# Four-layer graph network: grouped sort ranks, two-slot banks, an update on one engine, and four summing banks

## The edit

Four things are changed together. In the sort, four tiles make a group: eight one-hots are written one after another, the running count over the four tiles is one VectorE reduction over five strided inputs in place of four additions, TensorE adds the earlier tiles of the group by further matmuls (22 for a group in place of 12), and the row numbers are read off in halves of two tiles. In layer 1, two slots share a bank, four slots are copied out by one ScalarE instruction in place of four, and the contraction is spread over seven quads of eight. In layer 2's sums, 12 quads are loaded ahead in place of 8, six operand buffers stand in place of four, and four pairs of banks in place of two let the addition come four quads later, across the loop's turns too. In layer 2's update, all 38 products of a block are on VectorE.

```diff
@@ -60,6 +61,7 @@
 SLOTS_S = -(-((E + -(-N // G) * (P - 1)) // P) // (2 * BATCH_S)) * (2 * BATCH_S)
 PADS = -(-(NT * P - E) // P) + 1
 ROWS_D = (SLOTS_D + max(PADS, 6 * QUAD)) * P
+LEAD_C = 8
 PAIRS_S = -(-((E + NB * (PAIR * P - 1)) // (PAIR * P)) // 8) * 8
 ROWS_S = (PAIRS_S * PAIR + max(PADS, QUAD) + 1) * P
 
...
         node_s, loc_s = sb("node_s", [P, NT]), sb("loc_s", [P, NT])
         loc_d = sb("loc_d", [P, NT])
-        onehot = sb("onehot", [P, 4, BINS], F16)
-        before = sb("before", [P, 4, BINS], F16)
+        hots = sb("onehots_and_before", [P, 4, SETS + 1, BINS], F16)
         total = sb("total", [P, BINS])
         slots_i = sb("slots_i", [P, BINS], I32)
...
         cols_hot = [sb(f"cols_onehot{k}", [P, TPC, ROW], F16) for k in range(2)]
         table, row_of = sb("hist_table", [HI + 1, ROW]), sb("hist_row_of", [HI + 1, HI + 1, P])
-        counts = ctx.enter_context(nc.psum_tensor("hist_counts", [HI + 1, 512], F32))
-        hist = ctx.enter_context(nc.psum_tensor("hist", [P, 512], F32))
-        rank = ctx.enter_context(nc.psum_tensor("rank", [P, 4, 512], F32))
+        rank = ctx.enter_context(nc.psum_tensor("rank", [P, 2, SETS, 512], F32))
+        counts, hist = rank[0:HI + 1, 0, 0, :], rank[:, 0, 1, :]
         RS, RD = slice(0, ALL_S), slice(ALL_S, BINS)
 
         keys_in, keys_padded, keys_ready, dve_steps = sem("keys_in"), sem("keys_padded"), sem("keys_ready"), sem("dve_steps")
...
             attr_in = [sem2(f"attr_in{k}") for k in range(2)]
             rows_sent = [sem2(f"rows_sent{k}") for k in range(2)]
-            rows_built, hot, ranked, placed, pos_ready, pool_seen, sent = (
-                sem2("rows_built"), sem2("hot"), sem2("ranked"), sem2("placed"), sem2("pos_ready"), sem2("pool_seen"), sem2("sent"))
+            rows_built, hot, counted, ranked, placed, pos_ready, pool_seen, pe_seen, sent = (
+                sem2(n) for n in ("rows_built", "hot", "counted", "ranked", "placed", "pos_ready", "pool_seen", "pe_seen", "sent"))
...
@@ -469,40 +473,77 @@
 
                 @block.vector
                 def _(dve):
-                    dve.sem_inc(placed, 4)
-
-                    def chunk(c, k):
-                        for t in range(TPC + 2):
-                            if t < TPC:
-                                b, tile = t % 4, c * TPC + t
-                                nc.vector.tensor_scalar(onehot[:, b, RS], K["iota_h"][:, 0:ALL_S], key_s[:, bass.ds(tile, 1)], None, ALU.is_equal)
-                                nc.vector.tensor_scalar(onehot[:, b, RD], K["iota_h"][:, 0:ALL_D], key_d[:, bass.ds(tile, 1)], None, ALU.is_equal).then_inc(hot, 1)
-                                dve.wait_ge(hot, c * TPC + (t + 1))
-                                nc.vector.tensor_tensor(before[:, (t + 1) % 4, :], before[:, b, :], onehot[:, b, :], ALU.add)
-                            if t >= 2:
-                                r = t - 2
-                                b = r % 4
-                                dve.wait_ge(ranked, c * TPC + (r + 1))
-                                nc.vector.tensor_tensor_reduce(junk[:, b, RS], rank[:, b, RS], onehot[:, b, RS], 1.0, 0.0, ALU.mult, ALU.add, pos[:, k, 0, r:r + 1])
-                                nc.vector.tensor_tensor_reduce(junk[:, b, RD], rank[:, b, RD], onehot[:, b, RD], 1.0, 0.0, ALU.mult, ALU.add, pos[:, k, 1, r:r + 1]).then_inc(placed, 1)
-                        dve.wait_ge(sent, c + 1)
-                        dve.wait_ge(placed, c * TPC + (TPC + 4))
-                        nc.vector.tensor_copy(pos_i[:, k, :, :], pos[:, k, :, :]).then_inc(pos_ready, 1)
-
-                    with dve.Fori(0, PAIRS) as i:
-                        for k in range(2):
-                            chunk(2 * i + k, k)
-                    chunk(NCH - 1, 0)
+                    dve.sem_inc(placed, SETS)
+                    dve.sem_inc(counted, 1)
+
+                    def onehots(g, r):
+                        for j in range(SETS):
+                            key = bass.ds(g * SETS + j, 1)
+                            nc.vector.tensor_scalar(hots[:, r, j, RS], K["iota_h"][:, 0:ALL_S], key_s[:, key], None, ALU.is_equal)
+                            ins = nc.vector.tensor_scalar(hots[:, r, j, RD], K["iota_h"][:, 0:ALL_D], key_d[:, key], None, ALU.is_equal)
+                        ins.then_inc(hot, 1)
+
+                    def count(g, r):
+                        dve.wait_ge(hot, g + 1)
+                        dve.wait_ge(counted, g + 1)
+                        with nc.allow_low_precision(reason="whole numbers up to NT, exact in f16"):
+                            nc.vector.tensor_reduce(hots[:, (r + 1) % 4, SETS, :], hots[:, r, :, :].rearrange("p s b -> p b s"), AX.X, ALU.add).then_inc(counted, 1)
+
+                    def place(g, r, k, n, half):
+                        dve.wait_ge(ranked, g * 2 + (half + 1))
+                        for j in range(2 * half, 2 * half + 2):
+                            t = n * SETS + j
+                            nc.vector.tensor_tensor_reduce(junk[:, r % 2 * SETS + j, RS], rank[:, r % 2, j, RS], hots[:, r, j, RS], 1.0, 0.0, ALU.mult, ALU.add, pos[:, k, 0, t:t + 1])
+                            ins = nc.vector.tensor_tensor_reduce(junk[:, r % 2 * SETS + j, RD], rank[:, r % 2, j, RD], hots[:, r, j, RD], 1.0, 0.0, ALU.mult, ALU.add, pos[:, k, 1, t:t + 1])
+                        ins.then_inc(placed, 1)
+
+                    def step(first, c, l, ahead, last):
+                        g, r, k, n = first + l, l % 4, l // PER % 2, l % PER
+                        dve.wait_ge(placed, g * 2 + 2)
+                        if ahead + AHEAD < last:
+                            onehots(g + AHEAD, (r + AHEAD) % 4)
+                        place(g, r, k, n, 0)
+                        if ahead + AHEAD - 1 < last - 1:
+                            count(g + (AHEAD - 1), (r + AHEAD - 1) % 4)
+                        place(g, r, k, n, 1)
+                        if n == PER - 1:
+                            dve.wait_ge(sent, c + (l // PER + 1))
+                            dve.wait_ge(placed, g * 2 + (2 + SETS))
+                            nc.vector.tensor_copy(pos_i[:, k, :, :], pos[:, k, :, :]).then_inc(pos_ready, 1)
+
+                    for g in range(AHEAD):
+                        onehots(g, g)
+                    for g in range(AHEAD - 1):
+                        count(g, g)
+                    with dve.Fori(0, ROUNDS) as i:
+                        for l in range(ROUND):
+                            step(i * ROUND, i * 4, l, l, ROUND + AHEAD + 1)
+                    for l in range(PER):
+                        step(ROUNDS * ROUND, ROUNDS * 4, l, l, PER)
 
                 @block.tensor
                 def _(pe):
-                    with pe.Fori(0, NT // 4) as i:
-                        for b in range(4):
-                            pe.wait_ge(hot, 4 * i + b + 1)
-                            pe.wait_ge(placed, 4 * i + b + 1)
-                            nc.tensor.matmul(rank[:, b, 0:BINS], K["lower_h"][:, :], onehot[:, b, :], start=True, stop=False)
-                            nc.tensor.matmul(rank[:, b, 0:BINS], K["ones_h"][:, :], before[:, b, :], start=False, stop=False)
-                            nc.tensor.matmul(rank[:, b, 0:BINS], K["slotsize_h"][:, :], start_h[:, :], start=False, stop=True).then_inc(ranked, 1)
+                    def ranks(g, r):
+                        pe.wait_ge(hot, g + 1)
+                        pe.sem_inc(pe_seen, 1)
+                        pe.wait_ge(counted, g + 1)
+                        pe.sem_inc(pe_seen, 1)
+                        for j in range(SETS):
+                            if j % 2 == 0:
+                                pe.wait_ge(placed, g * 2 + (j // 2 + 1))
+                            to = rank[:, r % 2, j, 0:BINS]
+                            nc.tensor.matmul(to, K["lower_h"][:, :], hots[:, r, j, :], start=True, stop=False)
+                            for m in (SETS, *range(j)):
+                                nc.tensor.matmul(to, K["ones_h"][:, :], hots[:, r, m, :], start=False, stop=False)
+                            ins = nc.tensor.matmul(to, K["slotsize_h"][:, :], start_h[:, :], start=False, stop=True)
+                            if j % 2 == 1:
+                                ins.then_inc(ranked, 1)
+
+                    with pe.Fori(0, NG // 4) as i:
+                        for r in range(4):
+                            ranks(4 * i + r, r)
+                    for r in range(NG % 4):
+                        ranks(NG // 4 * 4 + r, r)
 
                 @block.gpsimd
...
@@ -1193,8 +1234,8 @@
     ITERS = SLOTS_S // BATCH_S
     QB = BATCH_S // QUAD
     RING = 4
-    share = lambda q: slice(q * len(products) // QB, (q + 1) * len(products) // QB)
-    ZROWS = P
+    PO = 2
+    share = lambda q: slice((q - 1) * len(products) // (QB - 1), q * len(products) // (QB - 1))
     with ExitStack() as ctx:
...
```

(99 more changed lines are left out.)

## What the kernel has to compute

```python
h = jnp.maximum(_layernorm(x, axis=-1), 0.0)                 # before each layer
x = x + L0(...)
x = x + L1(...)    # fctp messages: products of node_features[col] with edge_attr_32,
                   # segment_sum over row = src, then a dense update
x = x + L2(...)    # below
x = x + L3(...)
...
# layer 2
xj = node_features[col]
s, v = xj[:, :64], xj[:, 64:].reshape(e, 32, 3)
m0 = s @ Wm_ss * dist * INV8 + jnp.einsum('eui,ei->eu', v, r_vec) @ Wm_vv * (INV_SQRT3 * INV_SQRT32)
m1 = (s @ Wm_sv)[:, :, None] * r_vec[:, None, :] * INV8 + jnp.einsum('eui,uw->ewi', v, Wm_vs) * dist[:, :, None] * INV_SQRT32
...
agg = jax.ops.segment_sum(msg, row, num_segments=n)
u0 = jnp.einsum('nu,nv,uvw->nw', xs, a0, Wu_ss) * INV64 + jnp.einsum('nui,nvi,uvw->nw', xv, a1, Wu_vv) * (INV_SQRT3 * INV32)
u1 = jnp.einsum('nu,nvi,uvw->nwi', xs, a1, Wu_sv) * INV_SQRT2048 + jnp.einsum('nui,nv,uvw->nwi', xv, a0, Wu_vs) * INV_SQRT2048
```

## Where the time went without the edit

| what | value |
|---|---|
| time, median of three | 12115.18 us |
| the profiled execution's own time | 12123.64 us |
| its span | 12121.8 us |
| TensorE matmul busy | 8857.7 us (73%) |
| VectorE busy | 8254.1 us (68%) |
| GpSimd busy | 8156.2 us (67%) |
| ScalarE busy | 4573.0 us (38%) |
| sort's rank matmuls, first and last start | 170.4 and 2245.5 us |
| layer 1's copies of outer products, first and last start | 3872.9 and 5545.8 us |
| layer 2's summing matmuls, first and last start | 5798.3 and 6925.6 us |
| update's products on VectorE, first and last start | 7041.4 and 7685.6 us |

### Profiler output for the unedited kernel

How to read it: one execution, slowest core, us unless ns; L and a number is a source line. 1 busy time by engine, 2 the same in 40 slices (tenths; PEclk the granted TensorE clock), 3 DMA queues, 4 the chain that set the end, 5 groups by cost and what they waited for, 6 DMA issues and landing times. The chain is left out here.

```text
span 12121.8 us, 252263 instructions
## 1 busy us (share of the span) xinstructions
PE 8857.7 (73%) x61568; PEld 6062.0 (50%) x61569; DVE 8254.1 (68%) x26729; ACT 4573.0 (38%) x15914; POOL 8156.2 (67%) x12600
## 2 busy tenths in 40 slices
PE   5444444289995767776677766578888888888887
PEld 2000000057774544444455522267777777777776
DVE  7555555268885444443555579688888888888886
ACT  0000000046662222221222200066666666666665
POOL 2777777747774777772677645267777777777775
PEclk9999999999996888886899977699999999999998
DMA  4001110023332333331333366110000000000000
GB/s 140 26 25 27 26 27 27 17 51 77 77 77 50 77 76 77 76 76 34 90 91 91 74 115 116 34 26 21 21 21 21 21 21 21 21 21 21 21 21 21
DMA packets 901097, 598.03 MB, mean 49 GB/s; under 512 B 654029, under 2 KB 831011, under 8 KB 898312
## 3 DMA queue, kind: packets, MB, share of 16 engines
q0 software_dynamic: 235616, 359.73, 11.7%
q1 hardware_dynamic: 650440, 197.82, 9.0%
q10 hardware_dynamic: 14624, 35.51, 0.8%
HBM read 512.98 MB, written 79.56 MB: 49 GB/s over the span
## 5 line engine op out<-in xcount | busy, mean ns | idle before, releaser
L1237 POOL DMA_INDIRECT l1s_node_rows<-node_table,l1s_edge_rows x1216 | 1308.5, 1076 | 465.7 <-issue 349.6
L1580 POOL DMA_INDIRECT l2s_node_rows<-node_table,l2s_edge_rows x864 | 864.7, 1001 | 511.8 <-issue 258.1
L503 PE MATMUL rank<-onehot,lower_h 128*128 128x427 f16 x812 | 437.1, 538 | 1041.8 <-DVE onehot L479 986.4
L516 POOL DMA_INDIRECT rows_by_src<-row_s,pos_i x812 | 847.9, 1044 | 441.4 <-issue 441.4
L796 POOL DMA_INDIRECT l_source_rows<-node_table,l_edge_rows x880 | 877.4, 997 | 291.5 <-issue 206.9
L2284 POOL DMA_INDIRECT l_source_rows<-node_table,l_edge_rows x866 | 857.3, 990 | 298.9 <-issue 229.8
L516 POOL DMA_INDIRECT rows_by_dst<-row_d,pos_i x812 | 848.1, 1045 | 267.3 <-issue 267.3
L1346 ACT COPY l1s_outer<-l1s_p_outer 128x264 f32<-128x264 f32 x1216 | 403.1, 388 | 1349.2 <-PE l1s_p_outer L1322 1314.3
L1319 PE MATMUL l1s_p_outer<-l1s_edge_by_node,l1s_node_rows 128*64 128x128 f32 x4864 | 410.5, 322 | 583.2 <-DMA l1s_node_rows<-node_table,l1s_edge_rows 581.4
L503 PEld LDWEIGHTS rank<-onehot,lower_h 128*128 128x128 f16 x812 | 84.1, 104 | 1382.9 <-DVE onehot L479 1342.0
L1268 DVE TENSOR_TENSOR l_sums_s<-l_sums_s,l1s_p_sums_s 128x8 f32 x1280 | 204.7, 160 | 767.7 <-PE l1s_p_sums_v L1302 611.4
(11 more groups left out here) (546 smaller groups left out, 29085.2 us busy)
## 6 DMA issues: line engine op xcount, KB each, us to landing
l_xv_by<-h_turned_l SPq DMA_DIRECT2D x120, 320.0 KB
l_source_rows<-node_table,l_edge_rows POOLq DMA_INDIRECT x1746
l_xs_by<-h_turned_l SPq DMA_DIRECT2D x40, 640.0 KB
l1s_edge_rows<-rows_by_src SPq DMA_DIRECT2D x1216, 19.5 KB
l1s_node_rows<-node_table,l1s_edge_rows POOLq DMA_INDIRECT x1216
rows_by_src<-pad_rows_s ACTq DMA_DIRECT2D x16, 1053.0 KB
l2s_edge_rows<-rows_by_src SPq DMA_DIRECT2D x216, 78.0 KB
l_edge_rows<-rows_by_dst SPq DMA_DIRECT2D x220, 72.0 KB
```

The lines of the kernel that those rows point to most:

```text
L503: nc.tensor.matmul(rank[:, b, 0:BINS], K["lower_h"][:, :], onehot[:, b, :], start=True, stop=False)
L516: pool.indirect_dma_start(rows_, bass.IndirectOffsetOnAxis(ap=pos_i[:, k, o, t:t + 1].bitcast(U32), axis=0), tile[:, k, t, :], None).then_ ...
L1237: pool.indirect_dma_start(xg[q][:, s, :], None, table, bass.IndirectOffsetOnAxis(ap=pay[q][:, s, S_DST:S_DST + 1].bitcast(U32), axis=0)).t ...
L1580: pool.indirect_dma_start(xg[k][:, s, :], None, table, bass.IndirectOffsetOnAxis(ap=pay[k][:, s, S_DST:S_DST + 1].bitcast(U32), axis=0)).t ...
```

## On the chip

Faster: a run takes 1.7% less time than it did.

The changed kernel takes 11909.15 us (median of eight runs, 11896.41 to 11912.57) against 12112.97 us for the kernel before in the same runs: a ratio of 0.983, with a 95% interval of 0.9819 to 0.9841. It is 204 us faster. The profiled execution has a span of 11902.5 us, 219.3 us less than before's.

The account below looks back on a forecast made before the run. The prediction took GpSimd's indirect transfers to bound the sort and the gathers of layers 1 and 2. Gains of 75 (sort), 5 (layers) and 60 us (update) sum to 140, so 11975 us, 8 times in 10 between 11870 and 12080.

Parts of the forecast that it names:

- the ceiling of 154 us: Sort: the most the change can win, 0.19 us for each of about 28 held scatters a chunk, over 29 chunks.
- 75 us: Sort: half of the 154 us ceiling, won by short f16 operations in one burst and additions made one reduction.
- its worst case: Sort and update: half-speed reduction delays every scatter, 154 us lost; loads eat update's gain; about 12270 us; slower: chance 0.06.
- a gain of 5 us: Layers 1 and 2: fewer ScalarE copies and a longer lead remove nothing GpSimd waits for; 5 us counted.
- 60 us: Layer 2's update: all products on VectorE, 58.5 us a block with some waits in place of 64.5, for 10 blocks.

## Review

### Why the prediction was right in direction, and what was off in its parts

The change made the kernel 204 us faster, from 12113 to 11909 us; the prediction was 11975 us, a gain of 140. Two stages make nearly all of it. In the sort the scatters take 120 us less from first to last, 95 us net, since the first one starts 25 us later. Of the 120 us, 105 are holdups by VectorE that are gone, nearly all of them from a lockstep of the two engines, in which both repeat at one period and each scatter meets the same operation of the next tile. The other 15 are a scatter that is shorter by itself, 0.958 us in place of 0.967, which came with the products off GpSimd and not with the sort's change. In the update the products no longer share two engines that hold each other up: 111 us. The kernel before took 12116 us in the runs with one part at a time: with the grouped sort alone the time was 12031 us, with the update alone 11976 us, with the two layers' sums alone 12127 us.

**The sort is bound by GpSimd's scatters, and only what holds them up can be won: right.** After the change GpSimd issues 389 transfers in 500 us in place of 367, although VectorE's busy time there rises from 269 to 401 us. But the ceiling of 154 us was too high: it counted 28 held scatters in a chunk of 56. Over the whole sort of the kernel before they are 669 of 1624, or 23 a chunk, and lose 126 us.

**Half of the holdups would go, 75 us, because short operations come in one burst and the additions become a reduction: the size was off, and the reason was incomplete.** The scatters held up by more than 0.02 us fell from 669 to 175, and what they lose from 126 us to 21, so five sixths went and not half. That 75 us came near the net 95 us is in part luck: the ceiling was too high, the share too low, and the late start and the shorter scatter were in no term. The reduction was not the cause: with four additions in its place the scatters took 2091 us in place of 2090, and the kernel was 27 us faster than the changed one, because the reduction takes 4.26 us against 1.63 us for the additions and delays the first chunk. Nor is the grouping of TensorE's work needed to free the scatters: the run that adds work, two paragraphs below, has none of it.

The cause is a lockstep. A scatter takes 0.97 us and the next comes 0.30 us behind it. In the kernel before, a scatter that is due to end (its start plus 0.97 us) 0.13 us into a tile's first one-hot (401 columns, f16) ends only in the gap behind that. This explains 116 of 121 holdups in a stretch of 360 us. Tiles came every 1.46 us with few exceptions (605 of 786 steps between 1.45 and 1.47 us), so a scatter that ended in the gap was followed by one that was due 1.27 us later, inside the next tile's first one-hot, and waited 0.19 us for its gap, tile after tile. The Trainium skill, in "SBUF — State Buffer", section "Who interferes with whom", says that VectorE and GpSimd share a pair of ports that one holds for a whole instruction, that scalar-operand operations can take it and that a reduction never does. The trace agrees: all 504 scatters of the changed kernel that lay wholly inside a reduction took 0.98 us or less, and one-hots held scatters up.

The test that decides is a run that adds work. The kernel before with each tile's wide lookup done twice, which lengthens a tile to about 1.92 us, took 11978 us in place of 12121, and its scatters 2094 us in place of 2210. Its handovers between the engines are the old ones, so their number is not what holds scatters up. With the second lookup in one tile of four they took 2134 us. In the changed kernel with VectorE's operations in the old order, tile by tile, but each tile 1.32 us long, the lockstep returned in part and cost about 0.05 us for each of 272 scatters; there they took 2084 us. In the changed kernel itself a run of eight one-hots comes once in about 8 us: 173 of its 202 runs hold up one scatter and 29 hold up none. That its gain has the same source is read from this trace; the grouped sort's other differences were not taken apart further.

Open is which moment of a one-hot counts, since being due inside it is not enough. In the kernel before 634 of 658 scatters due in the first 0.32 us of a first one-hot were held up; with the second lookup 1 of 77 was, and most of those were due 0.19 us in. A scatter is exposed at its start too: with the second lookup in one tile of four, all 111 that started 0.09 to 0.17 us into a first one-hot took longer, by 0.06 us in the median.

**What was left out: the first scatter waits for a whole chunk of ranks, and now starts 25 us later.** The prediction named the reduction's speed only for its worst case, in which a slow reduction would have delayed every scatter. The reduction was that slow, 2.0 ns an element, and the scatters passed through it; only the first chunk paid.

**Layers 1 and 2 stay, with a gain of 5 us: right that they stay; the 5 us did not come.** Both are bound by gathers that GpSimd issues every 1.38 and 1.31 us. The two parts alone took 10 us more, with an interval from 1 us less to 22 us more, so a loss is not shown. Of the 13 us more that the changed kernel's trace has there, the 3 and 6 us in the gathers are less than what unchanged code varies by: layer 1's gathers took 1660 to 1678 us and layer 2's 1124 to 1130 us in the five kernels without this part. What comes back in all six kernels with it is a gap between the two layers' gathers of 252 to 254 us in place of 249 or 250; a new instruction of 3.5 us, which clears the four pairs of banks, stands there.

**The update: the mechanism was right, the term was too small, 60 us where 111 were measured.** I took 38 x 1.479 us a block and added over 2 us for waits. There were hardly any: VectorE waited once, 18.6 us for a load. And one product starts 1.41 us after the one before it (533.0 us over 379 steps), less than the 1.48 us that each takes, so a block takes 53.4 us and not 58.5. In the kernel before the products on VectorE averaged 2.10 us, with 4.2 us for the longest, about the length of one on GpSimd. The same section of the Trainium skill states that a VectorE operation with two inputs in SBUF and a GpSimd operation that reads SBUF exclude each other; the longest product of 4.209 us beside GpSimd's median of 4.129 us agrees.

**The last layer's 29 us were in no sum.** Its code is the same, and it took 4108 us before and 4079 us after. No one part brings them: it took 4101 us with the sort's change alone, 4093 us with the sums' alone, 4082 us with the update's alone, and 4086 us with nothing but the second lookup in the sort. These are single traces, and the kernel before stands at the slow end of their spread of 35 us (4073 to 4108). At each turn of the last layer's loop TensorE and VectorE wait for nothing that the profile shows: 105.5 and 95.0 us over 107 turns before, 66.9 and 79.6 us after. But that does not account for the difference: with the second lookup TensorE waited 102 us so and the layer took 4086 us, with the grouped sort alone 66 us and 4101 us. The cause is open. Where the instructions lie in memory is a guess that no run tests. Sixteen idle products put back into GpSimd's program did not bring it back (4084 us).

### What to carry to other kernels

Where an engine issues transfers at its own pace beside an engine with a steady loop, compare the two periods: if the steps of both are equal in the timeline and the transfers take longer than alone, they may be in lockstep. Then making the loop shorter, uneven or even longer may free them, as each did here. Leave elementwise work off GpSimd where VectorE can take it at its undisturbed speed: eight of 38 products on GpSimd made VectorE's other thirty slower than all 38 are alone. And expect some tens of us, in a kernel of 12 ms, from stages whose code no edit touched.

### What the runs showed of the hardware

- In the kernel before, a scatter due 0.13 us into a tile's first f16 one-hot took 0.19 us longer, and the one-hot beside it 0.38 or 0.39 us in place of 0.32 us: both pay. With tiles of 1.32 us it was due 0.26 us in and took 0.05 us longer.
- A scatter that started inside such a one-hot could take longer too. In the runs that work tile by tile it was 0.08 us for a start 0.11 us into the one-hot, 0.06 us at 0.13 and 0.02 us at 0.17, but nothing at 0.06 or at 0.20 us.
- The f16 additions mostly let scatters through. With four additions in place of the reduction 217 scatters of the whole sort were due inside them, and 55 were held up.
- A reduction of 2135 f16 elements took 4.26 us, 2.0 ns an element; four additions of 427 elements, one waiting for the other, took 1.63 us together.
- The undisturbed scatter took 0.967 us in the median in the kernels with products on GpSimd, 0.958 us in those without, and 0.971 us with the idle products: it goes with GpSimd's program, by 1% of each transfer, 15 to 21 us over the 1624 of the sort.
- TensorE's granted clock averaged 0.73 in 500 us of the changed sort, a mean over stretches at its higher level (1) and its lower (0.5), with TensorE busy for 275 us. It was 1.00 in the kernel before with the second lookup, busy for 266 us. The scatters came as often, 389 and 388 in those 500 us.
